# Another order of two streams' steps on each engine: one string for the whole run in place of one for a round

**Profile.** One profiled execution on the slowest core, in us unless ns is written; L12 is line 12 of the kernel. 1 busy time (PEld: TensorE's weight loads), 2 busy tenths in 40 slices (PEclk: granted clock), 3 DMA queues, 4 the chain that ended last, 5 costly groups with the idle time before them and its releaser, 6 DMA issues.

```text
span 1478.2 us, 23248 instructions
## 1 busy us (share of the span) xinstructions
PE 1321.5 (89%) x8600; PEld 1098.3 (74%) x8600; DVE 973.4 (66%) x2524; ACT 801.5 (54%) x2146; POOL 367.2 (25%) x213
## 2 busy tenths in 40 slices
PE   3989989899898998989989998999989999898987
PEld 2877778777777777877867777777778677687776
DVE  2387755876567665677656776577765777558774
ACT  1456644566446663566545665446644566445662
POOL 3133212322122222222222222222312223113320
PEclk9999999999999999999999999999999999999998
DMA  4000000000000000000000000000000000000000
GB/s 133 4 5 1 1 5 8 4 1 1 8 5 4 1 1 8 4 5 1 1 8 5 5 1 5 4 8 1 1 4 8 5 1 1 4 5 1 1 1 8
DMA packets 15330, 10.35 MB, mean 7 GB/s; under 512 B 3397, under 2 KB 14321, under 8 KB 15217
## 3 DMA queue, kind: packets, MB, share of 16 engines
q1 hardware_dynamic: 15217, 8.86, 2.1%
HBM read 6.76 MB, written 2.10 MB: 6 GB/s over the span
## 4 chain that ended last, share of the span: by engine, by line
PE 51%; DVE 28%; POOL 7%; ACT 7%; issue 6%; SPq 1%; DVEq 0%; POOLq 0%; ACTq 0%
PE ps L860 7%; PE ps L873 6%; PE ps L894 6%; PE ps L930 5%; DVE t L665 5%; PE ps L1016 5%; DVE t L666 4%; POOL rn L355 4%; PE ps L809 4%; DVE qk L647 4%; PE ps L960 3%; PE ps L826 3%; DVE ss L670 3%; PE ps L947 2%; PE ps L1026 2%
## 5 line engine op out<-in xcount | busy, mean ns | idle before, releaser
L355 POOL TENSOR_TENSOR rn<-ss,halfpow 128x16 f32<-128x16 f32 x64 | 236.4, 3694 | 561.5 <-DVE ss L672 561.5
L480 ACT ACTIVATE pb<-ps,nmax 128x192 f32<-128x192 f32 (+1 forms) x512 | 196.9, 392 | 145.3 <-DVE nmax L700 127.6
L960 PE MATMUL ps<-v,pT 128*128 128x64 f32 x1536 | 200.9, 267 | 0.0
L960 PEld LDWEIGHTS ps<-v,pT 128*128 128x128 f32 x1536 | 196.3, 192 | 1.0
L894 PE MATMUL ps<-wqkv_s,shT 128*128 128x512 f32 x384 | 179.7, 604 | 3.9 <-ACT shT L434 3.7
L930 PE MATMUL ps<-kT,qT 128*128 128x192 f32 (+1 forms) x1024 | 181.4, 302 | 0.0
L335 POOL TENSOR_TENSOR rstd<-arg,halfpow 128x2 f32<-128x2 f32 x96 | 66.9, 697 | 458.9 <-DVE arg L557 354.0
L700 DVE TENSOR_REDUCE nmax<-ps 128x2 f32<-128x256 f32 (+1 forms) x256 | 123.7, 487 | 52.5 <-PE ps L930 46.2
L930 PEld LDWEIGHTS ps<-kT,qT 128*128 128x128 f32 x1024 | 155.5, 192 | 3.2
L947 PE MATMUL ps<-ident,pb 128*128 128x128 f32 x768 | 130.0, 278 | 9.6 <-DVE pT L729 3.7
L860 PE MATMUL ps<-qT,kT 128*128 128x256 f32 x512 | 133.2, 386 | 5.1 <-ACT kT L417 5.1
(11 more groups left out here) (106 smaller groups left out, 2290.1 us busy)
## 6 DMA issues: line engine op xcount, KB each, us to landing
xin<-in_L_attn_x_dram SPq DMA_DIRECT2D x16, 128.0 KB, 2.1
out_dram<-fin SPq DMA_DIRECT2D x16, 128.0 KB, 1.8
wqkv_s<-in_L_ffn_wqkv_dram SPq DMA_DIRECT2D x1, 1536.0 KB
sq<-in_L_ffn_w_dram SPq DMA_DIRECT2D x1, 682.0 KB
wo_s<-in_L_ffn_wo_dram SPq DMA_DIRECT2D x1, 512.0 KB
sq<-in_mask_dram SPq DMA_DIRECT2D x1, 256.0 KB
rot<-in_rot_dram SPq DMA_DIRECT2D x1, 256.0 KB
wq_s<-in_L_attn_Wq_dram SPq DMA_DIRECT2D x1, 256.0 KB
```

The lines of the kernel that those rows point to most:

```text
L355: pool.tensor_tensor(rn[s][:, t, :], ss[s][:, t, :], halfpow[:, 0:2 * HEADS], ALU.pow).then_inc(rn_ready[s], 1)
L480: ins = act.activation(pb[s][2 * t + u % 2][:, e, keys(t)], B4[:, u % 2, :].rearrange("p (e n) -> p e n", e=2)[:, e, keys(t)], ACT.Exp, bi ...
L960: ins = pe.matmul(B4[:, 3, hd * DH:(hd + 1) * DH], pT[s][u % 2][:, e, b, :], v8[s][:, b, hd * DH:(hd + 1) * DH], start=(b == 0), stop=(b = ...
```

**Timings so far.**

| what | value |
|---|---|
| time, median of three runs (lowest to highest) | 1478.1 us (1477.15 to 1478.28) |
| the profiled execution's own time | 1480.0 us |
| its span | 1478.2 us |
| mean granted TensorE clock | 0.981 |
| PE busy | 1321.5 us (89%), 8600 matmuls |
| PE weight load busy | 1098.3 us (74%) |
| DVE busy | 973.4 us (66%) |
| ACT busy | 801.5 us (54%) |
| POOL busy | 367.2 us (25%) |

**Task.**

```python
def attn(x):                       # 8 heads of 64, one shared k and v
    xn = layer_norm(x, norm_g)
    q, (k, v) = heads(xn @ Wq), split(xn @ Wkv)
    q, k = l2norm(q * 16) * 4, l2norm(k) * 4
    o = softmax(q @ k.T) @ v
    return layer_norm(o @ Wout, out_norm_g)

def layer(x):                      # twice, each with its own weights
    q, k, v = split(shift_token(x) @ wqkv)
    q, k = rotary_xpos(l2norm(q) * q_scale, l2norm(k) * k_scale)
    x = x + local_attention(q, k, v, window=64) @ wo
    h = layer_norm(shift_token(x)) * ln_g + ln_b
    a, g = split(h @ w1 + b1)
    return x + (a * gelu(g)) @ w2 + b2

x = x + layernorm(attn(layernorm(x)))
x = x + layernorm(layer_1(layer_0(layernorm(x))))
```

**Patch.** Each engine's string now covers all eight rounds of both streams, and one loop over it replaces the assembly from rounds, with its split into head and tail. A stream's own steps keep their order; what the steps do and what they wait for is the same. Shown are the functions, GpSimd's strings, the old strings of VectorE and TensorE, and the beginning and the end of the new ones; the lines of TensorE's new string hold 100 steps, half a round.

```diff
 TURNS = {
-    "gpsimd": (2, (
-        "010011110000111100011100"
-    )),
...
-    "vector": (9, (
-        "0011000001111111110111110000100000100000000100110000110101101101101111010001101110100100"
-        "1000010000101011101000101101101111011110110111111000100010"
-    )),
-    "tensor": (10, (
-        "1001101001011111000000010100000000110100011111111010110111111010110001000000010100100000"
-        "0100010111110010010010001011011011111101101001000010110111111010010010000001001011101111"
-        "110111101111000110000111"
-    )),
+    "gpsimd": (
+        "0001110000111100011100010011110000111100011100010011110000111100011100010011110000111100011100010011"
+        "11000011110001110001001111000011110001110001001111000011110001110001001111000011110001110101"
+    ),
...
+    "vector": (
+        "0000100101111100000100000100000000100101000101101101101101110110001011110010100100000010001111100100"
+        "0110101101111011110111011110100001000101100110100111111101111000010000010000000001010100011010110110"
...
+    "tensor": (
+        "0000101000000000000000001110000111111110101101111110110100010000000011000100000100010111101001100000"
+        "0110110110111111011010000100101101111110100100100000010010111101111110110011101000100111111001110011"
+        "0111100000001010000000001101000111111110101101111110110100010000000011001000000100010111110001100000"
+        "0110110110111111011010010001010101111110100100100000010010110111111101101111000000101111111001110111"
+        "1110000000010100000000001100100111111110101101111110110100100000000010100100000100010111110000101000"
...
+        "0111100000001010000000001100100111111110101101111110101100100000000011000100000100010111101001100000"
+        "0110110110111111011010100000101101111110100100100000010010110111101111101111110110011101000111111111"
+    ),
 }
 
 
-def head(attention_block, layer_attention, layer_ffn, last_norm):
-
-    yield from attention_block()
-    for l in range(DEPTH - 1):
-        yield from layer_attention(l)
-        yield from layer_ffn(l)
-    yield from layer_attention(DEPTH - 1)
-
-
-def tail(attention_block, layer_attention, layer_ffn, last_norm):
-
-    yield from layer_ffn(DEPTH - 1)
-    yield from last_norm()
-
-
-def interleave(turns, *programs):
+def steps_of(rounds, s, parts):
+
+    for k in range(rounds):
+        attention_block, layer_attention, layer_ffn, last_norm = parts(s, k)
+        yield from attention_block()
+        for l in range(DEPTH):
+            yield from layer_attention(l)
+            yield from layer_ffn(l)
+        yield from last_norm()
+
+
+def run_streams(eng, rounds, name, parts):
 
     done = object()
+    programs = [steps_of(rounds, s, parts) for s in range(STREAMS)]
     for steps in programs:
         next(steps)
-    taken = [next(programs[int(s)], done) for s in turns]
-    assert taken.count(done) == len(programs), "steps without a turn"
-
-
-def run_streams(eng, rounds, name, parts):
...
-    first = parts(0, 0)
-    interleave(first_turns, chain(head(*first), tail(*first)), head(*parts(1, 0)))
-    for k in range(1, rounds):
-        mine = parts(0, k)
-        interleave(turns, chain(head(*mine), tail(*mine)), chain(tail(*parts(1, k - 1)), head(*parts(1, k))))
-    for _ in tail(*parts(1, rounds - 1)):
-        pass
-
-
+    taken = [next(programs[int(s)], done) for s in TURNS[name]]
+    assert taken.count(done) == STREAMS, "steps without a turn"
```

More of the change, by code:

```diff
@@ L1 @@
 from contextlib import ExitStack
-from itertools import chain
 import numpy as np
@@ L1045 @@
 TURNS = {
-    "gpsimd": (2, (
-        "010011110000111100011100"
-    )),
-    "scalar": (4, (
-        "0000111100000001110010011001111100011011000100100000001010100101010111111101000110101110"
-        "001100100000001011101010010101011011111111110111000111"
-    )),
-    "vector": (9, (
-        "0011000001111111110111110000100000100000000100110000110101101101101111010001101110100100"
-        "1000010000101011101000101101101111011110110111111000100010"
-    )),
-    "tensor": (10, (
-        "1001101001011111000000010100000000110100011111111010110111111010110001000000010100100000"
-        "0100010111110010010010001011011011111101101001000010110111111010010010000001001011101111"
-        "110111101111000110000111"
-    )),
-}
@@ new lines @@
+    "scalar": (
+        "0000001001011000000100111111001010011001100000000001011001001101111110110001110001110110001000000011"
+        "1100101100011001101111111111011100011100001111000000011011000101011111010010101001010000000010010011"
+        "0011011111110100010110110101001010000000111100011000111001101111111110110010111100001111000000111010"
+        "0001001111110100101010011000000000011001100101011111110010011010110011010010000000111101001100010110"
+        "1011111111101001110111000011110000000101101001001111110011001100010100000000011001100011011111110010"
+        "0111001010111000100000001111001010010101011011111111101111000111000101110000001001110001010111110011"
+        "0010100101000000000110101010010111111101000111001101010010100000001111010010101000111011111111110111"
+        "0001110000111100000001110100011001111100101010100100010000001011001000110111101110100110101100101010"
+        "1000000011110001100110011010111111111101110100110000111100000011001100010011111101010011000101000000"
+        "0010110001100101111111001001101011010011001000000011110001100101100110111111111101100011110001011100"
+        "0000101010100100111111010100110001001000000001010101001101111110110001011001101110001000000011110001"
+        "110001100110111111111010011111011111"
+    ),
@@ new lines @@
+    "vector": (
+        "0000100101111100000100000100000000100101000101101101101101110110001011110010100100000010001111100100"
+        "0110101101111011110111011110100001000101100110100111111101111000010000010000000001010100011010110110"
+        "1101111000101011110010100100001000010110111000010110110111110111001111110011000100010110010110011111"
+        "1111110000010000010000000001010100001110110110110111101000101111001010010000100001110011100001100111"
+        "0111101111100111011110000100010110011100011111111101010001000001000000000101010001011011011011011111"
+        "0000101111000110010000100000111101010001011011011111101110101111101000010001011001110001111111011101"
+        "0001000001000000001001010000110111011011011110000110111101001001000010000011110110000111001101111110"
+        "1110011111100010010001011001011001111111011101000100000100000000100110000111001101101101101100110011"
+        "1101001001000010000111011001000111001101111111110010111110100100000101100110001111111110110100010000"
+        "0100000000100101000110101101101101111100001011110010100100000010010111101000011010110111111011001111"
+        "1100011001000101100101100111111110110100010000010000000001010100011001110110110111010001101111000110"
+        "01000100000111010101000110101101111101111001111101101011011011001111"
+    ),
@@ new lines @@
+    "tensor": (
[4 more added lines that the diff above has]
+        "1110000000010100000000001100100111111110101101111110110100100000000010100100000100010111110000101000"
+        "0110110110111111011010100000101110111110100100010000010010111011110111101111001100000111111001111111"
+        "1001000000000101000000001101000111111110101101111110101100010000000101001000000100010111110010001000"
+        "0101110110111111011010010000101110111110100100100000010010111011111101111011100000001111111001111110"
+        "1100100000010010000000001101000111111110101101111110101100100000000010100100000100010111110010010000"
+        "0101110111011111011010000100101011111110100100100000010010110111111110111010101010000111111001111011"
+        "1110000000001001000000001101000111111110101101111110110100001000000011001000000100010110111000110100"
+        "0010110110111111011010010000101101111110100100100000010011110110111111101011111100000001111001111000"
+        "1111100000001010000000001101000111111110101101111110110100010000000101001000000100010111110011000000"
+        "0101110110111111011010001000101011111110100100010000010010111011111111010011001000011111111001111100"
+        "0111100000001010000000001100100111111110101101111110101100100000000011000100000100010111101001100000"
+        "0110110110111111011010100000101101111110100100100000010010110111101111101111110110011101000111111111"
+    ),
+}
```

**After the run.** Run time went up by 1.4%.

The changed kernel takes 1498.9 us (median of four runs, 1497.5 to 1499.7) against 1478.05 us of the kernel before (median of four): 20.8 us slower, a ratio of 1.0141 (95% interval 1.0124 to 1.0159).

What follows compares the result with a forecast made beforehand. TensorE, busy 89% of the span, was taken to bound the run. Gains of 3 us at the start, 7 us at seven boundaries and 1 us at the end sum to 11 us: 1478.1 to about 1467 us, range 1446 to 1483.

Steps and rivals of the forecast that it cites:

- If this follows the arrival of the data better, I estimate about 1 us for each boundary, 7 us.: Seven round boundaries, feed-forward meeting next norms: regrouped second-projection steps and more stream 1 steps cut TensorE's idling, 7 us won.
- The rival named in the forecast: Steps before their data hold back the other stream: 1.5 us lost at seven boundaries, about 1485 us; slower given 0.25.
- there I expect little: Middle of a round: new strings are the old one but for swaps of neighbours, so little change; no size given.
- Start, boundaries and end, forecast at 11 us: The three places where the strings differ: 3 us at the start, 7 at seven boundaries, 1 at the end.
- not by 3: Start: stream 1's first transposes and projection come earlier and fit between 25 and 45 us; 3 us won.
- the forecast had 1 us: End: stream 0's last steps step back behind stream 1's token shift, which heads the chain to the last store; 1 us.

**Why the forecast was wrong.**

**The main cause.** The forecast was 1467 us, faster; the kernel takes 1498.9 us against 1478.05. Of the 20.8 us lost, 16.6 hang on one step on VectorE: the normalisation of the first four heads of stream 0's attention block, which the new string puts 1 to 5 steps of stream 1 later. With that step alone put back the kernel takes 1482.3 us; with that step alone made late in the kernel before, it takes 1517.5 us. TensorE can't begin the next four heads before this step has read their PSUM banks, and VectorE doesn't reach it, because the step ahead of it waits for ScalarE's squares of stream 1 (6.01 us at the third boundary). TensorE's wait for it is 15.2 us in the changed kernel and 2.1 us with the step put back.

The Trainium skill ("PSUM — Partial Sum Buffer", section "Engine vs sequencer instructions") calls the queues of ScalarE, VectorE and GpSimd strictly first in, first out. The trace agrees: VectorE sat idle for 6.01 us in front of stream 1's squared norms while work whose data were there by about 592.5 us stood behind them until 598.2 us.

**The step that failed: "If this follows the arrival of the data better, I estimate about 1 us for each boundary, 7 us."** This term counted a gain at each place where one round's feed-forward meets the next round's norms, from the order of TensorE's steps alone; it didn't follow VectorE's string at the same place. A part of the new order there was in fact good: TensorE's wait for stream 0's normed input fell from 20.4 us to 8.0 us, and one boundary that had run at clocks of 0.94 and 0.92 ran at 1.00. But VectorE's late step held TensorE up a little further on, and three boundaries lost 6.0, 6.6 and 4.9 us by leaps.

**The rival named in the forecast had the mechanism and missed the size.** It said that a step placed before its data holds back the other stream, thought of TensorE's bunched second-projection steps and not of VectorE, priced that at 1.5 us at each of seven boundaries, and came to 1485 us, a time that the stated range, up to 1483 us, left out. Three boundaries lost three to four times that price. The price was short because the wait is not that of one step but of everything ahead of it: stream 1's projection on TensorE, the squares on ScalarE, the norms. And at the third boundary TensorE, once idle for 3.81 us, came back at half clock: eight matmuls took 2.04 us in place of 1.05.

**Of the middle of a round the forecast said "there I expect little", and that was wrong too.** Putting the middle of each round back in the old order gave 3.4 us with VectorE's step still late (1495.5 us), which is barely clear of noise, and 8.8 us beside the kernel with that step alone back (1473.45 against 1482.3 us). The new order made TensorE wait for ScalarE and VectorE in the softmax: it idled 31.3 us ahead of the transposes of the probabilities in the changed kernel, 9.6 before. With the middle alone put back 18.9 us of this are left, so a good part of the added wait comes from orders outside the middle. Nor were the swaps all of neighbours: on ScalarE some steps of stream 0 stand three steps of stream 1 earlier than before.

**Start, boundaries and end, forecast at 11 us, are worth 4.6 us** when VectorE's step and the middle are as before: that kernel takes 1473.45 us, a ratio of 0.9969 (0.9956 to 0.9982). How they share in it was not measured apart. At the start the changed kernel, paired step by step with the one before, is ahead by 0.1 us at 60 us, not by 3: stream 1's projection came some 11 us earlier, but stream 0's steps were pushed back by up to 3 us, and TensorE waited 0.96 us for VectorE's late step there too. In the last 20 us the changed kernel gains 1.6 us by the same pairing, where the forecast had 1 us.

**The eight table loads that the new ScalarE order brings were not the cause**, though at 1.283 us each they make 10.3 us of work: eight loads added to the kernel before left it at 1478.1 us (ratio 0.9995, 0.9984 to 1.0007). They fell where TensorE wasn't waiting for ScalarE. The added loads stand in the same rounds as the changed kernel's, but not between the very same steps. The kernel with VectorE's step and the middle put back has the changed kernel's own eight loads and still takes 1473.45 us.

The Trainium skill ("ScalarE: Activation LUTs", section "What ACT_TABLE_LOAD costs") gives 2.66 us for a switch, a drain included; by it eight switches would be an estimated 21 us, about the whole loss. The trace shows the load at 1.283 us, only 0.5 us of idle time ahead of 28 loads, and the run with eight more loads shows no cost that can be measured.

**What to carry to other kernels.**

A string of turns is a schedule of every engine together: when the order on one engine changes, follow each wait across the others, and ask of each step that moved back who is waiting for it. The dangerous place is a step that frees a buffer for the bottleneck engine and stands behind a step that waits for a long round trip of the other stream. Put that freeing step first even if the engine then idles: here VectorE was free for 34% of the span and TensorE for 11%, and putting the step first again gave back 16.6 us.

**What the runs showed of the hardware.**

In places the granted clock turned a small hole into a larger one. After an idle time of 3.81 us the next stretch of the changed kernel ran at a mean clock of 0.61, where the kernel with the step put back ran at 1.00 (the first two rows are the changed kernel's, the wait and what follows; then the other kernel's):

```profile
590.00:599.00 9.00, 5.55 (x31) 3.99 (x30) 3.15 (x9) 3.29 (x8) 3.05 (x2) 0.93 0.00 0
599.00:606.00 7.00, 6.64 (x30) 6.21 (x31) 0.91 (x2) 0.98 (x2) 0.54 (x1) 0.61 0.01 2
```

```profile
580.00:589.00 9.00, 9.00 (x57) 7.66 (x57) 3.10 (x14) 3.71 (x8) 0.70 (x1) 1.00 0.05 15
589.00:596.00 7.00, 6.85 (x51) 6.33 (x49) 3.65 (x11) 2.83 (x5) 3.59 (x2) 1.00 0.01 2
```

In 7 us TensorE did 30 matmuls in the one and 51 in the other, and it is busy nearly all of the time in both: a busy share alone doesn't show this loss, the clock's column does. The fall isn't the same each time: with the middle alone put back TensorE waited 3.80 us at the same place, did the next eight matmuls in 1.13 us, and the clock of the 7 us that followed was 0.76. Behind a wait of 1.43 us in the changed kernel (at 1144.7 us) the clock was 1.00. With VectorE's late step alone in the kernel before, TensorE's longer busy time, at a mean clock of 0.970, made a third of the loss, 13.7 of 39.5 us. Yet the changed kernel's mean clock, 0.989, is higher than the 0.981 of before, with boundaries like that at 748 to 772 us, which stay at the full clock, 2.4 GHz: a better mean clock goes with a slower kernel here.
